# Second attention layer: feature scale in the weights, residual as its own products, values in three fp32r terms

## What was changed

The scale ln1_w is multiplied into w1 once, ahead of the loop, when w1 is split into w1_hi and w1_lo (now head by head). The residual x, which is the same for all heads, is no longer added to each head's features. It is multiplied by the sum of w1 over the heads instead, in three fp32r terms, in a new stage `stream_features` of TensorE; TensorE forms that sum ahead of the loop, with 8 fp32 products by the identity. The features are thus rounded and subtracted straight from PSUM: y_hi by ScalarE, and y_lo by VectorE in place of GpSimd; yT is gone. The values are three fp32r products each, for which x1T is split into x1_hi (ScalarE) and x1_lo (GpSimd, `low_x`), and vw into vw_hi and vw_lo ahead of the loop. The diff from the end of the first mixture of experts on (before it stand the new tiles and semaphores, and w_rep of the first layer, which moves into memory that is reused later):

```diff
                     mm = pe.matmul(ps[:, 2, f:f + 1], w1[:, hd, f * P:(f + 1) * P], ln1[:, 1, hd:hd + 1],
                                    start=(hd == 0), stop=(hd == H1 - 1))
             mm.then_inc(b1_ready, 1)
+            for hd in range(H1):
+                mm = pe.matmul(ps[:, 3], ident[:], w1[:, hd], start=(hd == 0), stop=(hd == H1 - 1))
+            mm.then_inc(w1_summed, 1)
 
         @block.scalar
         def _(act):
...
 
             skewed(act, [(up, 1), (high, 0)], E)
 
+            act.wait_ge(ld_w1, N_W1)
+            act.activation(vw_hi[:], vw[:], ACT.Identity).then_inc(vw_split, 1)
             act.wait_ge(*EX_W.at(E - 1, "w1 lo"))
-            act.activation(w1_hi[:], w1[:], ACT.Identity).then_inc(w1_split, 1)
+            for hd in range(H1):
+                act.activation(w1_hi[:, hd], w1[:, hd], ACT.Identity, scale=ln1[:, 0, hd:hd + 1])\
+                   .then_inc(w1_split, 1)
+            act.wait_ge(w1_summed, 1)
+            act.activation(w1x_hi[:], ps[:, 3], ACT.Identity).then_inc(w1_split, 1)
 
         @block.vector
         def _(dve):
...
                 dve.wait_ge(scattered_y1[q], N_SENT_Y1)
             dve.wait_ge(b1_ready, 1)
             dve.tensor_tensor(b1_all[:], ps[:, 2, 0:4], b1[:], ALU.add).then_inc(l1_const, 1)
-            dve.wait_ge(w1_split, 1)
-            dve.tensor_tensor(w1_lo[:], w1[:], w1_hi[:].bitcast(F32), ALU.subtract)\
-               .then_inc(w1_split, 1)
+            dve.wait_ge(w1_split, H1 + 1)
+            dve.tensor_tensor(w1x_lo[:], ps[:, 3], w1x_hi[:].bitcast(F32), ALU.subtract).then_inc(w1_split, 1)
+            for hd in range(H1):
+                dve.scalar_tensor_tensor(w1_lo[:, hd], w1[:, hd], ln1[:, 0, hd:hd + 1], w1_hi[:, hd].bitcast(F32),
+                                         ALU.mult, ALU.subtract).then_inc(w1_split, 1)
 
         @block.gpsimd
         def _(pool):
...
 
         @block.gpsimd
         def _(pool):
-            def low(parts):
-                def part(b, p, u):
-
-                    for m in parts:
-                        pool.wait_ge(*QC_ACT.at(b, f"hi{m}"))
-                        pool.tensor_tensor(y_lo[:, 2 * m:2 * m + 2], yT[:, 2 * m:2 * m + 2],
-                                           y_hi[:, 2 * m:2 * m + 2].bitcast(F32), ALU.subtract).then_inc(*QC_POOL.step(f"lo{m}"))
-                return part
-
             def norm_outputs(b, p, u):
                 pool.wait_ge(*QB_DVE.at(b, "mean1"))
                 pool.tensor_tensor(rstd_o[:], mv_o[:, :, 1], eps[:], ALU.add)\
...
 
 
             pool.memset(v1[:, :, :, :, D:], 1.0).then_inc(l1_const, 1)
+            pool.wait_ge(vw_split, 1)
+            pool.tensor_tensor(vw_lo[:], vw[:], vw_hi[:].bitcast(F32), ALU.subtract).then_inc(vw_split, 1)
             pool.wait_ge(zeroed2, N_ZERO2)
 
             def masks(b, p, u):
...
                 pool.tensor_tensor(wgu_lo[:, e], wgu[:, e], wgu_hi[:, e].bitcast(F32), ALU.subtract)\
                     .then_inc(*WG_POOL.step("lo"))
 
+            def low_x(b, p, u):
+                pool.wait_ge(*XP_ACT.at(b, "hi"))
+                pool.tensor_tensor(x1_lo[:, p], x1T[:, p], x1_hi[:, p].bitcast(F32), ALU.subtract)\
+                    .then_inc(*XP_POOL.step("lo"))
+
             first_norm, second_norm = norm_keys(""), norm_keys("n ")
-            skewed(pool, [(masks, 1), (rows_of, 4), (first_norm, 0), (split, 2), (low((0, 1)), 2), (norm_outputs, 1),
-                          (residual, 0), (second_norm, 0), (low((2,)), 2), (low((3,)), 2), (norm_route, 3),
-                          (send, 4), (chosen_of, 3), (sent, 4)], B,
-                    opening=[(first_norm, 0), (residual, 0), (second_norm, 0), (masks, 1), (norm_outputs, 1)])
+            skewed(pool, [(masks, 1), (rows_of, 4), (first_norm, 0), (split, 2), (norm_outputs, 1),
+                          (residual, 0), (second_norm, 0), (norm_route, 3),
+                          (low_x, 0), (send, 4), (chosen_of, 3), (sent, 4)], B,
+                    opening=[(first_norm, 0), (residual, 0), (second_norm, 0), (masks, 1), (norm_outputs, 1),
+                             (low_x, 0)])
 
         @block.vector
         def _(dve):
...
                                       rstd_o[:, s:s + 1], ALU.subtract, ALU.mult)\
                        .then_inc(*QB_DVE.step(f"n{s}"))
 
-            def features(heads):
+            def low(parts):
                 def part(b, p, u):
-                    for n in heads:
-                        dve.wait_ge(*QC_PE.at(b, f"y{n // 2}"))
-                        dve.scalar_tensor_tensor(yT[:, n], ps[:, 1 + n // 2 % 2, (n % 2) * L:(n % 2 + 1) * L],
-                                                 ln1[:, 0, n:n + 1], x1T[:, p], ALU.mult, ALU.add)\
-                           .then_inc(*QC_DVE.step(f"y{n}"))
+                    for m in parts:
+                        dve.wait_ge(*QC_ACT.at(b, f"hi{m}"))
+                        dve.tensor_tensor(y_lo[:, 2 * m:2 * m + 2].rearrange("p h t -> p (h t)"), ps[:, 1 + m % 2],
+                                          y_hi[:, 2 * m:2 * m + 2].rearrange("p h t -> p (h t)").bitcast(F32),
+                                          ALU.subtract).then_inc(*QC_DVE.step(f"lo{m}"))
                 return part
 
             def residual(b, p, u):
...
                 dve.tensor_tensor(xs[:, p, :, :, D + 1], e_top[:], rk[:].unsqueeze(2).broadcast_to([P, ST, K]),
                                   ALU.mult).then_inc(*own.step("gate"))
 
-            features03, features45, features67 = features(range(4)), features((4, 5)), features((6, 7))
-            skewed(dve, [(scores(0), 1), (stream, 0), (scores(1), 1), (placed, 4), (outputs, 1), (features03, 2), (finish, 4),
-                         (output_stats, 1), (norm1, 0), (features45, 2), (norm2, 0), (features67, 2),
+            skewed(dve, [(scores(0), 1), (stream, 0), (scores(1), 1), (placed, 4), (outputs, 1), (low((0, 1)), 2), (finish, 4),
+                         (output_stats, 1), (norm1, 0), (low((2,)), 2), (norm2, 0), (low((3,)), 2),
                          (residual, 3), (norm_outputs, 1), (rows_norm, 3), (turned, 0), (rows_turned, 3),
                          (clip, 0), (pick, 3)], B,
                    opening=[(stream, 0), (norm1, 0), (norm2, 0), (scores(0), 1), (scores(1), 1), (outputs, 1), (turned, 0), (clip, 0),
...
         def _(act):
 
             act.activation(first_use[:], one[:], ACT.Exp)
+
+            def high_x(b, p, u):
+                act.wait_ge(*QA_DVE.at(b, "x1T"))
+                act.activation(x1_hi[:, p], x1T[:, p], ACT.Identity).then_inc(*XP_ACT.step("hi"))
 
             def exps(b, p, u):
                 act.wait_ge(*QA_DVE.at(b - 1, "q1"))
...
             def high(parts):
                 def part(b, p, u):
                     for m in parts:
-                        act.wait_ge(*QC_DVE.at(b, f"y{2 * m + 1}"))
-                        act.activation(y_hi[:, 2 * m:2 * m + 2], yT[:, 2 * m:2 * m + 2], ACT.Identity)\
+                        act.wait_ge(*QC_PE.at(b, f"y{m}"))
+                        act.activation(y_hi[:, 2 * m:2 * m + 2].rearrange("p h t -> p (h t)"), ps[:, 1 + m % 2],
+                                       ACT.Identity)\
                            .then_inc(*QC_ACT.step(f"hi{m}"))
                 return part
 
...
                    .then_inc(*WG_ACT.step("hi"))
 
             skewed(act, [(scores(0), 1), (values(1), 1), (scores(1), 1), (split, 2), (high((0, 1)), 2), (high((2,)), 2),
-                         (high((3,)), 2), (features, 2), (exps, 0), (values(0), 0), (weights, 3)], B)
+                         (high((3,)), 2), (features, 2), (high_x, 0), (exps, 0), (values(0), 0), (weights, 3)], B)
 
         @block.tensor
         def _(pe):
...
             def values(s):
                 def part(b, p, u):
                     if s == 0:
-                        pe.wait_ge(*QA_DVE.at(b, "x1T"))
+                        pe.wait_ge(vw_split, 2)
+                        pe.wait_ge(*XP_ACT.at(b, "hi"))
                     for n in (2 * s, 2 * s + 1):
                         half = n % 2
+                        w_hi, w_lo = (w[:, 4 * half:4 * half + 4].rearrange("p h d -> p (h d)")
+                                      for w in (vw_hi, vw_lo))
+                        x_hi, x_lo = (x[:, p, s * P:(s + 1) * P] for x in (x1_hi, x1_lo))
                         pe.wait_ge(*QA_ACT.at(b, ("k1", "q1", "v0", "v1")[n]))
-                        pe.matmul(ps[:, 2 - n % 2], x1T[:, p, s * P:(s + 1) * P],
-                                  vw[:, 4 * half:4 * half + 4].rearrange("p h d -> p (h d)"), start=True,
-                                  stop=True).then_inc(*QA_PE.step(f"v{n}"))
+                        pe.matmul(ps[:, 2 - n % 2], x_hi, w_hi, start=True, stop=False)
+                        pe.matmul(ps[:, 2 - n % 2], x_hi, w_lo, start=False, stop=False)
+                        if n == 0:
+                            pe.wait_ge(*XP_POOL.at(b, "lo"))
```

(45 more changed lines are left out.)

## The computation

```python
_x = _ln(x, ln0_w, ln0_b, -1)
q = jnp.exp(jnp.clip(_x @ qw + qb, -10.0, 10.0)).reshape(B, L, -1, H)
k = jnp.exp(jnp.clip(_x @ kw + kb, -10.0, 10.0)).reshape(B, L, -1, H)
v = (x @ vw + vb).reshape(B, L, D, H)
kv = jnp.cumsum(jnp.einsum('blah,bldh->bladh', k, v), axis=1)
qkv = jnp.einsum('blah,bladh->bldh', q, kv)
den = jnp.einsum('blah,blah->blh', q, jnp.cumsum(k, axis=1))[..., None, :]
y = x[..., None] + _ln(qkv / den, ln1_w, ln1_b, (-2, -1))
y = y.reshape(B, L, D * H)
h1 = jax.nn.relu(y @ w1 + b1)
return jax.nn.relu(h1 @ w2 + b2) + x
```

## The kernel as it stood

| what | before |
|---|---|
| median of 3 runs | 706.33 us (704.64 to 707.05) |
| the profiled execution: its time, its span | 705.12 us, 703.4 us |
| TensorE busy, weight load busy | 541.1 us (77%), 456.1 us (65%) |
| VectorE busy | 433.1 us (62%) |
| GpSimd busy | 335.9 us (48%) |
| ScalarE busy | 243.9 us (35%) |
| TensorE busy from 390 to 550 us, in stretches of 20 us | 18.93 to 19.73 us of each 20 |

### Its profile

How to read it: one execution, slowest core, us unless ns; L and a number is a source line. 1 busy time by engine, 2 the same in 40 slices (tenths; PEclk the granted TensorE clock), 3 DMA queues, 4 the chain that set the end, 5 groups by cost and what they waited for, 6 DMA issues and landing times.

```text
span 703.4 us, 12998 instructions
## 1 busy us (share of the span) xinstructions
PE 541.1 (77%) x3928; PEld 456.1 (65%) x3929; DVE 433.1 (62%) x1371; ACT 243.9 (35%) x517; POOL 335.9 (48%) x519
## 2 busy tenths in 40 slices
PE   1678787778613999955879999999999976179980
PEld 1455564556413999953667989788797965068870
DVE  4667668776441555335695979889796834335653
ACT  0345543445312444602314241523424121135540
POOL 6203544553451455533143555575757565516661
PEclk9888868887655999956999999999999987579995
DMA  1653436600002224010000000100000100013216
GB/s 39 256 202 100 129 124 281 264 23 17 16 16 70 60 68 166 26 52 23 1 16 1 16 16 2 32 12 4 15 0 17 61 16 15 31 50 84 84 55 179
DMA packets 33625, 46.42 MB, mean 66 GB/s; under 512 B 6422, under 2 KB 27805, under 8 KB 30896
## 3 DMA queue, kind: packets, MB, share of 16 engines
q1 hardware_dynamic: 28464, 36.43, 15.7%
q0 software_dynamic: 5120, 9.47, 4.1%
HBM read 22.62 MB, written 24.36 MB: 67 GB/s over the span
## 4 chain that ended last, share of the span: by engine, by line
PE 40%; DVE 22%; issue 16%; POOL 11%; ACT 4%; DMA 4%; SPq 1%; POOLq 1%; DVEq 0%; ACTq 0%
PE ps L1158 5%; DVE o L1446 4%; PE ps L1686 4%; DVE mx L851 3%; PE ps L1001 3%; POOL xe L670 3%; PE ps L1611 2%; PE ps L1691 2%; PE ps L1882 2%; PE ps L1622 2%; POOL y_lo L1296 2%; DMA emb<-in_embed,ids_s 2%; DVE stats_o L1454 2%; PE ps L1171 2%; DVE yT L1475 2%
## 5 line engine op out<-in xcount | busy, mean ns | idle before, releaser
L670 POOL DMA_INDIRECT xe<-xs,slot_u x64 | 64.9, 1014 | 21.0 <-issue 17.3
L1686 PE MATMUL ps<-y_hi,w_hi 128*128 128x256 f32 x256 | 64.7, 291 | 5.9 <-ACT y_hi L1566 5.9
L1255 POOL DMA_INDIRECT y<-ye,dst_u x40 | 40.2, 1005 | 53.1 <-issue 26.9
L1296 POOL TENSOR_TENSOR y_lo<-yT,y_hi 128x512 fp32r<-128x512 f32 x32 | 41.7, 1314 | 49.3 <-ACT y_hi L1566 49.2
L1686 PE MATMUL ps<-y_hi,w_lo 128*128 128x256 f32 x256 | 61.5, 279 | 0.0
L1566 ACT ACTIVATE y_hi<-yT 128x512 fp32r<-128x512 f32 x32 | 20.2, 632 | 113.3 <-DVE yT L1475 113.3
L1733 POOL DMA_INDIRECT y<-yo,dst_u x40 | 38.8, 971 | 37.1 <-DVE dst_u L1796 29.9
L1001 PE MATMUL ps<-xT,w_rep 128*128 128x256 f32 x128 | 47.0, 529 | 10.9 <-DVE xT L822 10.5
L943 ACT ACTIVATE hi_t<-ps,bias_lo,lo_rows 128x256 fp32r<-128x256 f32 x64 | 31.9, 561 | 66.2 <-PE ps L1001 66.0
L1686 PEld LDWEIGHTS ps<-y_hi,w_hi 128*128 128x128 f32 x256 | 48.2, 188 | 8.3 <-ACT y_hi L1566 5.2
L1686 PEld LDWEIGHTS ps<-y_hi,w_lo 128*128 128x128 f32 x256 | 48.1, 188 | 0.0
(11 more groups left out here) (263 smaller groups left out, 1442.7 us busy)
## 6 DMA issues: line engine op xcount, KB each, us to landing
xe<-zeros SPq DMA_DIRECT2D x10, 1024.0 KB, 3.9
xe<-xe SPq DMA_DIRECT2D x8, 325.0 KB, 3.2
xt<-xe SPq DMA_DIRECT2D x40, 65.0 KB, 1.8
y<-zeros SPq DMA_DIRECT2D x2, 1024.0 KB, 3.9
w1e<-in_w1e SPq DMA_DIRECT2D x2, 1024.0 KB, 5.0
w2e<-in_w2e SPq DMA_DIRECT2D x2, 1024.0 KB, 5.1
w<-in_w SPq DMA_DIRECT2D x2, 1024.0 KB, 5.4
wgu<-in_wgu SPq DMA_DIRECT2D x2, 1024.0 KB, 6.4
```

Of the source, the lines that this page charges most:

```text
L670: pool.indirect_dma_start(out=rows, out_offset=bass.IndirectOffsetOnAxis(ap=slot_u[:, p, s, k:k + 1], axis=0), in_=xs[:, p, s, k], in_offs ...
L1255: pool.indirect_dma_start(out=y1, out_offset=bass.IndirectOffsetOnAxis(ap=dst_u[:, p, j:j + 1], axis=0), in_=ye[:, p, j], in_offset=None, ...
L1296: pool.tensor_tensor(y_lo[:, 2 * m:2 * m + 2], yT[:, 2 * m:2 * m + 2], y_hi[:, 2 * m:2 * m + 2].bitcast(F32), ALU.subtract).then_inc(*QC_P ...
L1686: pe.matmul(ps[:, 3 + n, 0:L], w[:, hd, n * P:(n + 1) * P], y_hi[:, hd], start=(hd == 0 and w is not w1_lo), stop=False)
```

## Expected

The prediction took TensorE's products to bound the loop, and TensorE then VectorE the stretch ahead of it. Its terms, +12 ahead, +2 products, -9 shorter path, +10 GpSimd's order, summed to +15 us: 721 us, range 711 to 729.

## On the chip

Change in run time: +4.6%.

The changed kernel takes 739.42 us (median of 4 runs, 736.23 to 741.17) against 706.69 us (704.64 to 708.58): the ratio is 1.0459, 95% interval 1.0407 to 1.051. The change costs some 33 us.

A forecast was written before the change was run, and what follows sets the result against it.

The forecast's parts named there:

- GpSimd's order: In four loop rounds, low_x ahead of the sends delays choices, masks and outputs some 2.5 us after slack of one: +10.
- the 9 us that a shorter path to TensorE's operands was to bring: In the loop: y_hi wait of 0.56 us filled, VectorE's feature step and GpSimd's slow subtraction off the path: -9.
- Ahead of the loop: Before the loop: 16 more fp32 matmuls, 11 us, with ScalarE's copy and the sum's remainder, delay split and first rows: +12.
- +2 us for TensorE's products: In the loop: values fall from 3.9 to 2.8 us per round, residual adds 1.4; net +0.3 per round, +2 in eight.
- The reading that shortened latency would pay in the last rounds: Last two rounds of the loop: counted within the -9 us for the shorter path to y_hi and y_lo.

## Review

### Why the prediction was wrong

The prediction was 721 us, range 711 to 729. The measured 739.42 us is slower, as forecast, but outside the range. The main cause of the outcome is the place of one GpSimd instruction, the subtraction that gives x1_lo. It waits for ScalarE and holds back the sends behind it, and with them the choices, the masks and TensorE's outputs. With it moved from ahead of GpSimd's sends to VectorE, and nothing else changed, the kernel took 716.2 us, 23 us less than the 739.42 of the full change. With only the split of x1T, this subtraction and ScalarE's copy ahead of it, added to the kernel before, it took 725.68 us against 707.43. Two terms of the forecast failed. The cost of GpSimd's order, put at 10 us, was 22.0, above all because nothing was put down for the slow clock behind TensorE's waits. And the 9 us that a shorter path to TensorE's operands was to bring did not come.

**Ahead of the loop, +12 us forecast: right in total, partly by luck.** The forecast put the sum of w1 over the heads, ScalarE's copy and the sum's remainder on the way to the first rows. The first copy of x1T came 12.3 us later. The single terms differed. The sum's 8 products (16 records in the trace) took 9.23 us and not 11; the granted clock rose from 0.50 to 1.00 while they ran. The split of w1 in eight scaled pieces took 5.30 us instead of 4.33, which the prediction left out, and in the profiled execution the bias products ahead of the sum started 1.0 us later (298.95 against 297.95 us; 298.14 with the subtraction on VectorE). With one of the eight products of the sum the first rows came 8.6 us earlier, so the sum does lie on the path.

**Products and latency in the loop, +2 us for TensorE's products and -9 for a shorter path to y_hi and y_lo: the -9 failed.** The forecast named one wait of TensorE for y_hi, 0.56 us, and no sum behind the 9; in the kernel before, TensorE's waits for y_hi and y_lo from 297 to 600 us come to 6.8 us in all. The waits for y_hi did vanish, and with the subtraction on VectorE the three rounds after the fifth copy of x1T took 91.8 us against 94.45 in the kernel before, 0.9 us less each. But the part before them (four rounds) took 1.0 us more in that kernel, and the part after the eighth copy 3.4 us more. In that last part the residual's 12 products run without values of the same round to save on: from the projection of the sixth sequence to that of the seventh it took 23.43 us against 22.19, and from there to that of the eighth 21.76 against 20.43. The reading that shortened latency would pay in the last rounds was not borne out. Net, the two terms made about +2 us and not -7.

**GpSimd's order, +10 us forecast: this step failed by its size.** The mechanism was right: "They delay the choices, the masks and TensorE's outputs by some 2.5 us after a slack of about one". The delay came to little more than forecast: in the four rounds the outputs started 12.55 us later in all than in the kernel before, counted from each round's copy of x1T, and 11.9 later than with the subtraction on VectorE. But the order cost 22 to 23 us. These things were missed:

- The granted clock falls to 0.50 behind these waits, for some 5 to 6 us in the first such round, and the forecast put nothing down for it. When TensorE was given idle products in the two waits, the clock stayed at 1.00, and the rounds with waits and what follows them were 7.9 us shorter, though the outputs started no earlier. The Trainium skill ("TensorE: Matmul & The Clock Gate", "HAM oscillation — how this bites in real kernels") says that a gap in TensorE's work can return it to the slow clock, which is paid anew in every turn of a loop. The trace agrees: 0.50 in the round with the waits, 1.00 in all stretches from 390 to 570 us once the subtraction had moved.
- The masks wait for the sends to land, not only to be issued. In the changed kernel the chain of waits has 3.41 us from the start of the last send to its landing. Behind it the masks start 10.4 us after the round's copy of x1T, where the kernel before had 6.25 (445.97 after 439.72). The Trainium skill ("SBUF — State Buffer", "The DMA setup-cost knee") puts the fixed cost of a transfer at about 2 us, mostly completion latency. The trace agrees for this send: less the 1.19 us of issue, 2.2 us remain.
- TensorE waits twice, 1.92 and 1.95 us in the first such round, and its outputs start 3.75 us later there, not 2.5.

Together, in the 36.0 us between the profiled executions: 12.3 us ahead of the loop, 22.0 by GpSimd's order (739.4 - 716.6 = 22.8 us, less 0.8 that lie ahead of the loop), and the remaining 1.7 by the products and the shorter latency together. Of the order's share about 12 us are the later outputs and 8 to 10 the fallen clock (7.9 us measured; up to 10 by estimate, since with the idle products the outputs started 1.9 us later still). One profiled execution of each kernel stands behind this.

### What to carry to other kernels

An engine that works through a fixed list passes a wait on to everything behind it in the list. Before a new step with a late input is put on a lightly loaded engine, look at what stands behind it and who waits for that; here 0.73 us of work, put ahead of sends that were ready, cost 23 us, and with the same step on the busier VectorE the rounds took 30.4 to 31.0 us, no longer than before the change (31.1 to 31.7). A stall of TensorE in a loop that otherwise keeps it at its full clock is to be priced with the slow stretch behind it, not by its own length: here some 12 us of delay brought 8 to 10 us of slow clock with them. And work that folds a scale or a sum into the weights once is only cheap if it does not end last on the way into the loop; here it did, and the first rows came 12.3 us later.

### What the runs showed of the hardware

- Two gaps of 1.9 us each, with five short products of 8 columns between them, were followed by a granted clock of 0.50 (1.2 of 2.4 GHz): the same eight output products took 2.09 us instead of 1.14. With products in most of the first gap and part of the second it stayed at 1.00, though TensorE still waited 1.15 us there.
- During the 64 bias products of one column each the granted clock fell from 1.00 to 0.50 and stayed there (1.00 from 298 to 300 us of the kernel before, 0.53 from 300 to 302, 0.50 after that), while TensorE's records are busy throughout. It came back to 1.00 while the sum's products of 512 columns ran behind them: the window from 314 to 316 us has 0.81, where the first of them started at 310.35.
- VectorE split w1 by eight scaled subtractions of 128x512 in 5.30 us in one kernel and in 7.19 us in another that started them 10 us earlier. There the first of them ran beside a subtraction of GpSimd (128x1024, 2.34 us) and took 2.63 us; the other seven took 0.74 us each, as all eight did in the first kernel. No run took the two apart.
